# Cross-attention with a routed feed-forward: queries in three groups, and a key stack in long runs without padding

**Trace summary.** How to read it: one execution, slowest core, us unless ns; L and a number is a source line. 1 busy time by engine, 2 the same in 40 slices (tenths; PEclk the granted TensorE clock), 3 DMA queues, 4 the chain that set the end, 5 groups by cost and what they waited for, 6 DMA issues and landing times.

```text
span 294.1 us, 6535 instructions
## 1 busy us (share of the span) xinstructions
PE 242.7 (83%) x2312; PEld 191.1 (65%) x2312; DVE 203.1 (69%) x548; ACT 146.4 (50%) x333; POOL 138.1 (47%) x148
## 2 busy tenths in 40 slices
PE   2779978879978989999897979777659999999950
PEld 1659757658767778777575647445347888888730
DVE  7795484755755867767997678967954656555586
ACT  4437644535725758485565554474112555554310
POOL 8695141500762505647333076842084477774400
PEclk9999995868979999999999985977877999999995
DMA  5928999588799798949689531130023132341045
GB/s 170 244 85 170 250 157 195 121 218 167 108 183 223 128 239 128 263 63 229 134 157 208 193 109 28 24 113 0 1 61 85 36 108 73 95 91 43 1 159 175
DMA packets 41073, 38.51 MB, mean 131 GB/s; under 512 B 4373, under 2 KB 37153, under 8 KB 41042
## 3 DMA queue, kind: packets, MB, share of 16 engines
q1 hardware_dynamic: 39122, 33.83, 53.7%
q0 software_dynamic: 1920, 4.27, 5.3%
HBM read 29.14 MB, written 9.92 MB: 133 GB/s over the span
## 4 chain that ended last, share of the span: by engine, by line
PE 59%; DVE 22%; DMA 9%; issue 4%; SPq 3%; ACT 2%; POOL 0%; POOLq 0%; DVEq 0%
PE bank L1313 13%; DVE negm L1442 6%; PE bank L994 5%; PE bank L960 5%; PE bank L1019 5%; PE bank L1336 4%; PE bank L1011 4%; PE bank L983 4%; DMA cx<-in_ctx_dram 3%; PE bank L1042 3%; DMA x_all<-in_x_dram 2%; PE bank L1002 2%; DMA q_parts<-qp 2%; PE bank L1340 2%; PE bank L1062 2%
## 5 line engine op out<-in xcount | busy, mean ns | idle before, releaser
L1442 DVE TENSOR_REDUCE negm<-bank 100x1 f32<-100x361 f32 x128 | 63.6, 527 | 37.0 <-PE bank L994 36.8
L775 ACT ACTIVATE probs<-bank 128x400 f32<-128x400 f32 x96 | 45.6, 510 | 30.7 <-PE bank L1011 29.8
L994 PE MATMUL bank<-kst,qst 115*100 115x361 bf16 x128 | 38.2, 338 | 8.0 <-DVE negm L1442 6.7
L644 POOL TENSOR_TENSOR kr<-kf,kp 128x361 f32<-128x361 f32 x14 | 12.1, 864 | 53.9 <-ACT kp L751 53.8
L1011 PE MATMUL bank<-qst,kst 115*128 115x100 bf16 x384 | 33.9, 220 | 3.1 <-ACT qst L767 2.8
L1313 PE MATMUL bank<-w_experts,xTb 128*128 x120 | 33.0, 412 | 1.0 <-DVE xTb L1692 1.0
L1011 PEld LDWEIGHTS bank<-qst,kst 115*128 115x128 bf16 x384 | 24.7, 104 | 12.2 <-ACT qst L767 4.4
L700 POOL DMA_INDIRECT xg<-xn_rows,row_in x20 | 22.2, 1108 | 18.7 <-DVE row_in L1673 12.9
L1680 DVE TENSOR_TENSOR hid<-bank,sil 128x256 f32<-128x256 f32 (+1 forms) x28 | 11.8, 423 | 24.9 <-ACT sil L815 24.9
L815 ACT ACTIVATE sil<-bank 128x256 f32<-128x256 f32 (+1 forms) x28 | 10.7, 383 | 36.2 <-PE bank L1313 36.2
L706 POOL DMA_INDIRECT expert_rows<-yr,row_out x20 | 20.2, 1009 | 18.0 <-DVE yr L1700 14.1
(11 more groups left out here) (189 smaller groups left out, 491.0 us busy)
## 6 DMA issues: line engine op xcount, KB each, us to landing
kst<-k_parts SPq DMA_DIRECT2D x32, 270.8 KB, 5.4
w_experts_raw<-in_L_ffn_w_dram SPq DMA_DIRECT2D x24, 256.0 KB, 5.7
k_parts<-kp SPq DMA_DIRECT2D x14, 270.8 KB, 6.5
cx<-in_ctx_dram SPq DMA_DIRECT2D x8, 256.0 KB, 6.4
yb<-expert_rows SPq DMA_DIRECT2D x8, 200.0 KB
kst<-k_parts SPq DMA_DIRECT2D x16, 90.2 KB, 6.5
qst<-q_parts SPq DMA_DIRECT2D x7, 200.0 KB, 6.3
q_parts<-qp SPq DMA_DIRECT2D x4, 300.0 KB, 5.9
```

The source lines that it names most:

```text
L775: act.activation(probs[g % 2][:, c, :], s_bank[c][:, 0:GQ], ACT.Exp, scale=SCALE).then_inc(s_exp, 1)
L994: pe.matmul(bank[banks[h]][0:SQ, 0:SK], queries(b, 0, ROWS, h), kst[b.odd][0:ROWS, h, 0:SK], start=True, stop=True).then_inc(s_m_mm, 1)
L1442: ve.tensor_reduce(negm[:, h:h + 1, 0], bank[banks[h]][0:SQ, 0:SK], AX_X, ALU.max, negate=True).then_inc(s_m_rd, 1)
```

**Timings so far.**

| what | value |
|---|---|
| median of 3 runs | 296.67 us (295.33 to 298.09) |
| the profiled execution's own time | 295.84 us |
| its span in the trace | 294.1 us |
| mean granted TensorE clock | 0.906 of full speed |
| busy: TensorE, VectorE, ScalarE, GpSimd | 242.7, 203.1, 146.4, 138.1 us |
| DMA packets | 41073, of them 37153 under 2 KB; 38.51 MB |

**Reference program.**

```python
x = x + xattn(layernorm(x), ctx)      # Q = ln(x) Wq + bq; K, V = ctx Wk + bk, ctx Wv + bv
                                      # softmax(Q K^T / 4) V, heads joined, times Wo, plus bo
x = x + ffn(layernorm(x))             # shared swiglu, plus top-2 experts with their scores
```

**Modification.** The key parts are laid out in DRAM as part, dimension, head, time (the columns of Wk and its bias are reordered on the chip to match), with 362 instead of 361 columns and without padding to 384 in SBUF, so that a row of the stack is loaded for eight heads as one run of 8 x 362 x 2 = 5792 bytes; a store is now three pieces of 724 bytes for each partition. The last of the three context chunks is handled with its 105 rows instead of 128. The queries are normalised, projected, cut and stored in three groups: batch 0, batches 1 to 3, batches 4 to 7, the last inside iteration 0, with its cut on GpSimd. The product of the value bias with Wo moves to iteration 0 as well, and the output bias is added to each batch instead of to all at once.

```diff
-        k_dram = [nc.dram_tensor(f"k_parts{i}", [KC, HM, HD, PARTS, SK], BF16, kind="Internal").ap() for i in range(3)]
+        k_dram = [nc.dram_tensor(f"k_parts{i}", [KC, PARTS, HD, HM, SKE], BF16, kind="Internal").ap() for i in range(3)]
...
-        kst = [place(wb_at + (6 + i) * ONE, f"kst{i}", [ROWS, H, SKP], BF16) for i in range(2)]
+        kst = [place(wb_at + (6 + i) * ONE, f"kst{i}", [ROWS, H, SKE], BF16) for i in range(2)]
...
-        first_max_banks = [4 + h % 2 for h in range(H)]
+        first_max_banks = [2 + h % 2 for h in range(H)]
+        second_max_banks = [4 + h % 2 for h in range(H)]
...
+        QUERIES = [range(1), range(1, HB), range(HB, B)]
...
# SyncE: store_k and stack_k
-                sp.dma_start(k_dram[b.n % 3][m].rearrange("h d k t -> (h d) k t"), kp_of(b)[:, m, :, :]).then_inc(d_k[m], 16)
+                sp.dma_start(k_dram[b.n % 3][m].rearrange("k d h t -> (d h) k t"), kp_of(b)[:, m, :, :]).then_inc(d_k[m], 16)
...
-                    sp.dma_start(kst[b.odd][first:first + parts * HD, m * HM:(m + 1) * HM, 0:SK],
-                                 k_dram[b.n % 3][m][:, :, 0:parts, :].rearrange("h d k t -> (d k) h t")
+                    sp.dma_start(kst[b.odd][first:first + parts * HD, m * HM:(m + 1) * HM, :],
+                                 k_dram[b.n % 3][m][0:parts].rearrange("k d h t -> (k d) h t")
...
# SyncE: the order of the prologue
+            sp.dma_start(x_all[:, 0, :], x[0]).then_inc(d_x[0], 16)
             sp.dma_start(wkv_sb[:, 0, :, :], wk.rearrange("(c p) n -> p c n", p=P)).then_inc(d_wkv[0], 16)
             sp.wait_ge(s_const, 2)
             load_ctx(at(0))
-            for first, last in ((0, 96), (96, SQ)):
-                sp.dma_start(x_all[first:last, :, :], x[:, first:last, :].rearrange("b q d -> q b d")).then_inc(d_x, 16)
-            sp.dma_start(wkv_sb[:, 1, :, :], wv.rearrange("(c p) n -> p c n", p=P)).then_inc(d_wkv[1], 16)
...
             load_ctx(at(1))
+            load_x(1)
+            sp.dma_start(wkv_sb[:, 1, :, :], wv.rearrange("(c p) n -> p c n", p=P)).then_inc(d_wkv[1], 16)
+            load_ctx(at(2))
+            load_ctx(at(3))
+            sp.wait_ge(s_kones, 2)
+            store_k(at(0), 0)
+            stack_k(at(0), 0)
+            store_k(at(0), 1)
+            stack_k(at(0), 1)
+            store_k(at(1), 0)
+            store_q(0, 0)
+            store_q(0, 1)
+            store_k(at(1), 1)
+            stack_q_parts(0)
+            stack_k(at(1), 0)
+            stack_k(at(1), 1)
+            load_x(2)
+            store_k(at(2), 0)
+            store_k(at(2), 1)
             sp.dma_start(wo_sb[:, :, :], wo.rearrange("(c p) n -> p c n", p=P)).then_inc(d_late, 16)
...
-            load_ctx(at(2))
-            load_ctx(at(3))
-            sp.wait_ge(s_kones, 6)
-            store_k(at(0), 0)
-            store_k(at(0), 1)
-            stack_k(at(0), 0)
-            store_q(0, 0)
-            store_k(at(1), 0)
-            store_q(0, 1)
-            stack_k(at(0), 1)
-            store_k(at(1), 1)
-            stack_q_parts(0)
-            stack_k(at(1), 0)
-            stack_k(at(1), 1)
-            store_k(at(2), 0)
-            store_k(at(2), 1)
 
             def iteration(i, weights):
-                if i.n == 1:
+                if i.n == 2:
                     stack_q_parts(1)
...
                 stack_k(i.plus(2), 1)
-                if i.n == 0:
+                if i.n == 1:
                     for m in range(KC):
                         store_q(1, m)
...
# GpSimd
-            split_k(at(0))
-            gp.wait_ge(s_qp, KC)
-            for n in range(1, 5):
-                split_k(at(n))
+            split_part(at(0), 0)
+            rstd_of(2, QUERIES[1])
+            gp.wait_ge(s_rstd, 2)
+            split_part(at(0), 1)
+            split_k(at(1))
+            split_k(at(2))
+            rstd_of(3, QUERIES[2])
...
+            split_k(at(3))
+            for m in range(KC):
+                cut_query(2, m)
+            split_k(at(4))
...
# TensorE: the prologue
             ctx_transposes(at(0))
+            xn_transposes(0)
+            for m in range(KC):
+                query(0, m)
...
             for m in range(KC):
                 project_k(at(0), m)
+            pe.wait_ge(s_bk, 1)
             ctx_transposes(at(1))
-            xn_transposes(0)
+            pe.wait_ge(s_select, 1)
+            pe.wait_ge(s_qf, KC)
+            for n in range(G):
+                select_heads(n)
             project_k(at(1), 0)
+            pe.wait_ge(s_sel_ev, G)
+            xn_transposes(1)
             for m in range(KC):
-                query(0, m)
+                query(1, m)
             project_k(at(1), 1)
-            pe.wait_ge(s_bv, 1)
-            for c in range(KC):
-                mm = pe.matmul(m_bank[1][0:SQ, 0:D], bv_wide[:, c, :], wo_sb[:, c, :], start=(c == 0), stop=(c == KC - 1))
-            mm.then_inc(s_bias_mm, 1)
-            xn_transposes(1)
             pe.wait_ge(s_wkv_lo, 2)
             project_v(at(0))
-            pe.wait_ge(s_select, 1)
-            pe.wait_ge(s_qf, KC)
             pe.wait_ge(s_xt, 2 * KC)
-            for n in range(G):
-                select_heads(n)
-            pe.wait_ge(s_bias, 1)
-            ctx_transposes(at(2))
-            pe.wait_ge(s_sel_ev, G)
-            for m in range(KC):
-                query(1, m)
...
                 max_scores(at(0), h, first_max_banks)
+                if h == 0:
+                    ctx_transposes(at(2))
...
# TensorE: inside iteration 0
+                    if g == 1 and i.n == 0:
+                        pe.wait_ge(s_k_ev, 4 * KC)
+                        xn_transposes(2)
                     scores(i, g, 1)
                     maximum(1)
+                    if g == 3 and i.n == 0:
+                        bias_product()
+                        pe.wait_ge(s_bias, 1)
+                    if g == 2 and i.n == 0:
+                        for m in range(KC):
+                            query(2, m)
...
# VectorE: between the maxima of an iteration
-                    if h in (3, 6) and b.n == 1:
-                        cut_query(1, h // 3 - 1)
-                    if h == HM and b.n == 2:
-                        ve.wait_ge(s_bias, 1)
-                        link(ve.tensor_tensor(x_all[:, :, :], x_all[:, :, :],
-                                              out_bias[:, :].unsqueeze(1).to_broadcast([SQ, B, D]), ALU.add))
...
+                    if h == 1 and b.n == 1:
+                        normalise_x(s_xn, 3, QUERIES[2])
...
+                    if h == 5 and before:
+                        add_bias(b.plus(-2))
+                    if h == 7 and b.n == B - 1:
+                        add_bias(b.plus(-1))
+                        add_bias(b)
...
+            def add_bias(b):
+                link(ve.tensor_tensor(x_all[:, b.n, :], x_all[:, b.n, :], out_bias[:, :], ALU.add))
```

More of the change, by code:

```diff
@@ L307, in xattn_ffn @@
         s_iota = sem("iota_ready")
-        d_x = sem("x_in")
+        d_x = [sem(f"x_in{i}") for i in range(3)]
         d_wkv = [sem("wk_in"), sem("wv_in")]
@@ L425, in xattn_ffn @@
         O0 = 2
+        xnT_banks = (0, 2, 6)
+        q_banks = (2, 0, 6)
         block = ctx.enter_context(nc.Block())
@@ L449, in shift_bank, with wkv_columns @@
             return first_mt_bank if b.n == 0 and m == 0 else mt_bank[m]
+        def wkv_columns(t, i, by):
+            t = t[:, i, :, :].rearrange("p c n -> p (c n)")
+            if i:
+                return t
+            order = "p (m h d) -> p m d h" if by == "h" else "p (m d h) -> p m d h"
+            return t.rearrange(order, h=HM, d=HD)
         def weight_parts(e):
@@ L495, in stack_q_parts @@
                     for k in range(copies):
-                        sp.dma_start(qst[half][first + k:first + copies * HD:copies, :, built:HALF],
+                        sp.dma_start(qst[half][first + k * HD:first + (k + 1) * HD, :, built:HALF],
                                      q_dram[part, :, cols].rearrange("(h d) t -> d h t", d=HD)).then_inc(d_qst[half], 16)
@@ L516, in load_weights, with load_x @@
                     sp.dma_start(dst, w.rearrange("(c p) n -> p c n", p=P)).then_inc(d_w[e], 16)
+            def load_x(g):
+                batches = slice(QUERIES[g][0], QUERIES[g][-1] + 1)
+                for first, last in ((0, 96), (96, SQ)):
+                    sp.dma_start(x_all[first:last, batches, :], x[batches, first:last, :].rearrange("b q d -> q b d")
+                                 ).then_inc(d_x[g], 16)
             def store_rows(batches):
@@ L605, in _, with ones_rows @@
             pair_of_ones = float(np.array([0x3F803F80], np.uint32).view(np.float32)[0])
[L606 to L614, removed]
+            gp.wait_ge(s_gp, 1)
+            def ones_rows(i):
+                gp.memset(kst[i][ONES:ROWS, :, :].rearrange("r h t -> r (h t)").bitcast(F32), pair_of_ones).then_inc(s_kones, 1)
             def rstd_of(round_, batches):
```

(144 more changed lines are left out.)

144 lines of the change are left out of this document (79 added, 65 removed).

**Outcome.** The edit cost 4.4% of the run time.

The changed kernel took 309.0 us (306.96 to 312.79, 10 runs) against 295.73 us for the kernel before beside it: ratio 1.0441, 95% interval 1.0389 to 1.0493. It is slower by 13 us, where 292.5 us was forecast.

The account below looks back on a forecast made before the run. The prediction took the kernel as bound by order: a prologue to about 47 us, one iteration a batch, then the experts. Its terms, -5 +2 -1 +0.5 = -3.5 us, gave 293.2 us, lowered to 292.5 us; range 286 to 298.

Parts of the forecast that it names:

- 5 us to be gained ahead of iteration 0: Prologue: with batch 0 going alone, its maximum products start at 28 to 30 us instead of 33.92 us, 5 us gained.
- 1 us to be gained by stacking the second queries an iteration later: Load queue: stacking queries 4 to 7 moves one iteration later, with fewer loads beside it, 1 us gained.
- the little put down for longer runs: Key stack loads: runs of 5792 instead of 722 bytes also free the DMA engines, so 292.5 instead of 293.2 us.
- the first score products of iteration 0: End of the prologue before the change: the forecast had these products follow the maximum products of batch 0 at 46.92 us.
- The key store that it put at some 5 us: Key stack of batch 0, the rival limit in the prologue: stored, then loaded, each leg some 5 us.
- iteration 0 would lose 2 us to the work moved into it: Iteration 0: gets 2.87 us of projection, its transposes and the bias product, VectorE loses the query cut; 2 us lost.
- a 9.99 us context load: Load queue before the change: after the query store and seven loads, 9.99 us until the context lands at 90.06 us.
- The bias added batch by batch: Each batch: eight VectorE operations like the 0.33 us one, some of them on the chain, 0.5 us lost.
- The way to slower that the prediction named: Iteration 0 takes back all 5 us and GpSimd's query cut delays the key stack another 4 us: 300 us; slower 0.15.

**Why the prediction was wrong.**

The main cause, outright: the change moved loads in the one queue that SyncE issues in order, to places where the DMA engines were already full (busy share 1.06 from 38 to 54 us and 0.99 from 99 to 116 us before the change), and engines waited for them. Moved were the load of x for batches 4 to 7, those of the output constants, and the storing and stacking of queries 4 to 7 through DRAM. With only those put back to their old places, and the work still where the change puts it, the kernel took 298.07 us, ratio 1.0098 (1.0055 to 1.0140), instead of 309.0 us, ratio 1.0441. With the old order of rows and key parts in DRAM as well it took 295.06 us, ratio 1.0035 (0.9993 to 1.0078). So the steps that failed are terms of the forecast's sum: 5 us to be gained ahead of iteration 0, where the maxima of batch 1 began 8.0 us later; 1 us to be gained by stacking the second queries an iteration later, which cost some 4 us; and the little put down for longer runs (0.7 us), where the new layout cost 3.0 us.

1. **The work of batches 4 to 7 leaves the chain, for 5 us gained.** Their work left it; their load did not. The load of x for batches 4 to 7 was issued at 40.9 us, behind the query and key stacks, and landed at 53.18 us. VectorE, which also runs in order, had the statistics of that x ahead of the context work of iteration 0, and stood idle 11.05 us; TensorE stood idle 10.27 us behind it. The maxima of batch 1 began at 56.19 instead of 48.17 us. I had followed the instructions to their new place and not asked when their operand would be there. With that x loaded early alone the maxima began at 49.62 us, and VectorE ran into the next deferred load, waiting 4.83 us for the output constants.

2. **The 5 us would not have come with the loads in their old places either.** The maxima of batch 0 did begin at 27.2 us, 6.5 us earlier and somewhat better than forecast. But they are not the end of the prologue. The maxima of batch 1 need the next key stack, issued from 38.1 us (before: from 38.5 us), behind the store and the stacking of the queries, and landing some 10 us after issue. With those loads at their old places these maxima began at 48.88 us, against 48.17 us before, and with the old layout as well at 47.71 us: the lead turned into waits of 4.38 us (TensorE behind a 2.06 us memset that VectorE now does after the maxima) and 2.99 us. The step that failed is taking the first piece of work after the change as the limit, instead of the last arrival before the next stage. (The 46.92 us that the forecast read as the first score products of iteration 0 is the chain's last piece of them; in the timeline before the change they begin at 45.93 us. The key store that it put at some 5 us like the load has a median of 6.5 us on the page.)

3. **That iteration 0 would lose 2 us to the work moved into it was pessimistic.** From its first maximum product it took 20.66 us, with the projection and bias product inside, and 20.69 us before; without the long wait ahead of it, with the loads at their old places, 21.36 us.

4. **That stacking the second queries one iteration later would gain 1 us had the wrong sign.** Iteration 1 gained 4.4 us, but iteration 2 is where the first expert weights are loaded, and there the stack, the context, the weights and the next key stack shared the engines: TensorE waited 5.33 us for the context and 1.98 us for the key stack, and iterations 2 and 3 lost 8.8 us. With the stacking (and the other moved loads) back in its old place and the layout as changed, iterations 1 to 3 took 55.2 us together instead of 59.3 us. With the context put ahead of the stack and the weights behind the key stack, iteration 2 took its usual 16.84 us, but iteration 3 waited 4.62 us for a key stack. I had also read the old chain, which names a 9.99 us context load, as if TensorE had stood still for it; the timeline shows 0.69 us of idle time.

5. **That longer runs free the DMA engines missed the price.** In uncrowded stretches key loads landed in a median of 4.3 us instead of 4.8 us with runs of 724 bytes; with six loads each the spreads overlap (3.5 to 5.0 and 3.9 to 4.9 us). The Trainium skill (DMA: Bandwidth & Descriptors, "Specifications") gives 512 bytes as the least transfer for line rate. The old 722 bytes are above that, and the gain of only 0.5 us here agrees. What was not priced is that the new row order of the key stack forces one on the query stack: a 200 KB query load landed in a median of 8.6 us with all seven loads written to 16 adjacent rows, and of 6.2 us when six of them wrote every third row again (in a kernel whose scores are then other numbers). With that alone undone, iteration 4 began at 131.6 instead of 136.2 us in the profiled execution. The Trainium skill (SBUF — State Buffer, "Door 1: The DMA port swizzle") says that DMA bandwidth depends on how many of the 16 SBUF ports the rows reach; worked out from its table, as an estimate, 16 adjacent rows from row 0 reach four ports, and every third of 48 eight. The landing times agree in direction; the ports themselves no run here shows.

6. **The bias added batch by batch** cost next to nothing: a median of 0.47 us an operation, and iteration 1 took 16.84 us with it, as long as an undisturbed iteration before. The forecast overlooked what it replaced: before, one VectorE operation of 2.55 us in iteration 1 added the bias to all batches, and TensorE waited 1.94 us for a maximum behind it. Part of the 4.4 us that iteration 1 gained may come from there; no run separates the two.

The way to slower that the prediction named, GpSimd's query cut delaying a key stack, is not the main cause: with that cut still on GpSimd and only the loads put back, the kernel took 298.07 us. Its 300 us lay 9 us below the measured time, and the range of 286 to 298 us missed it by 11 us. What stays open is the exact share of the query rows within the layout, which as a whole is worth 3.0 us (298.07 against 295.06 us, side by side): with those rows alone undone the ratio fell from 1.0441 to 1.0397 (1.3 us, with overlapping intervals), while the profiled executions differ by 4.6 us at the start of iteration 4.

**What to carry to other kernels.**

When work is put later, put its load where the DMA engines have room, not where the work now stands: look for the DMA share of each stretch and ask what is issued ahead of the load. Before counting a gain at the front of a pipeline, find the last arrival that the next stage waits for, here a key stack behind the store and the stacking of the queries. And a layout that lengthens one transfer's runs has to be priced on every other transfer whose rows it ties down.

**What the runs showed of the hardware.**

A wait cost more than its length, because TensorE's granted clock fell after it. These are stretches (start:end, length, busy times) of the kernel with loads and layout as before: an iteration that ends in a wait of 2.63 us, the one behind it, the next, and the six microseconds in which the clock was at the lower of its two levels, 0.50 of full speed, that is 1.2 GHz.

```profile
core 0: us, PE busy (x) PEld busy (x) DVE busy (x) ACT busy (x) POOL busy (x), PEclk, DMA share, GB/s
68.59:88.07 19.48, 15.88 (x222) 13.03 (x223) 12.02 (x34) 11.45 (x24) 9.76 (x10) 1.00 1.00 173
88.07:108.13 20.06, 18.79 (x222) 15.59 (x223) 11.21 (x27) 11.45 (x24) 4.38 (x7) 0.83 0.88 198
108.13:124.97 16.84, 15.87 (x223) 13.10 (x223) 12.43 (x36) 11.45 (x24) 8.60 (x9) 1.00 0.79 170
90.00:96.00 6.00, 5.46 (x31) 4.64 (x29) 1.91 (x5) 3.44 (x8) 0.00 (x0) 0.50 1.09 233
```

The same products (222 on record) took 18.79 us at a mean granted clock of 0.83, against 15.88 us at 1.00 in the iteration ahead of them, so 2.9 us on top of the 2.63 us of idle time. Where TensorE had been idle for 5.33 us in the changed kernel, six transposes took 1.54 instead of 0.85 us. Not every wait has this price: behind the wait of 1.98 us that ended at 128.07 us in the changed kernel, the granted clock stayed at 1.00 up to the next iteration.

SyncE's own issues were slowed too: in the crowded stretch behind the key stack a single load took up to 2.62 us to issue, and some 0.4 us elsewhere, so a crowded stretch holds up not only the transfer but all that is issued behind it.
